# Four graph layers on one core: a root ahead of product copies, a later set of one-hots, own PSUM banks, one matmul for eight spill levels

**Trace summary.** The page is one execution under the profiler, slowest core; times in us unless marked ns, Lnnn a source line. Parts: engine busy times, 40 slices in busy tenths (PEclk is TensorE's granted clock), DMA queues, the critical chain, the costliest instruction groups (busy, mean ns, idle before and its releaser), DMA issues.

```text
span 948.1 us, 10617 instructions
## 1 busy us (share of the span) xinstructions
PE 459.5 (48%) x3759; PEld 393.3 (41%) x3772; DVE 493.6 (52%) x1706; ACT 248.5 (26%) x381; POOL 568.3 (60%) x648
## 2 busy tenths in 40 slices
PE   1545759839657836161708013222226014284757
PEld 0213428728657836161708012122226013284756
DVE  5648385796668450849493415344351025467261
ACT  5756665652013310101010102020202024333220
POOL 4204767377374017777777477777772777777740
PEclk9859979979787978576868555555556557596978
DMA  9999999862123012323232212222221222232210
GB/s 360 429 401 418 399 386 387 326 191 52 24 49 55 23 32 54 75 55 76 54 74 54 54 53 70 59 75 53 75 51 42 53 54 53 53 75 55 54 51 25
DMA packets 36473, 117.97 MB, mean 124 GB/s; under 512 B 10425, under 2 KB 22465, under 8 KB 32065
## 3 DMA queue, kind: packets, MB, share of 16 engines
q1 hardware_dynamic: 17664, 79.29, 21.2%
q0 software_dynamic: 18176, 37.76, 17.7%
q10 hardware_dynamic: 576, 0.20, 0.1%
HBM read 106.61 MB, written 10.60 MB: 124 GB/s over the span
## 4 chain that ended last, share of the span: by engine, by line
POOL 30%; PE 27%; DVE 19%; issue 12%; DMA 9%; ACT 3%; ACTq 0%; SPq 0%; DVEq 0%; POOLq 0%
POOL big L643 24%; PE bank L947 7%; DMA work<-in_adj_dram 6%; POOL work L643 6%; PE bank L1081 4%; PE bank L1042 3%; PE bank L980 3%; PE bank L1010 2%; DVE sel_mem L1523 2%; PE bank L957 2%; PE bank L866 2%; DMA big<-table,index 2%; DVE moments L1469 1%; DVE work L1538 1%; PE bank L1031 1%
## 5 line engine op out<-in xcount | busy, mean ns | idle before, releaser
L643 POOL DMA_INDIRECT big<-table,index x305 | 296.9, 973 | 178.1 <-issue 91.5
L643 POOL DMA_INDIRECT work<-table,index x239 | 230.1, 963 | 87.5 <-issue 72.6
L730 ACT ACTIVATE work<-work 128x4096 bf16<-128x4096 uint32 x32 | 115.7, 3615 | 71.1 <-DMA work<-in_adj_dram 41.6
L1042 PE MATMUL bank<-ranked,sel_mem 128*128 128x128 f32 x512 | 65.2, 295 | 86.6 <-DVE sel_mem L1523 86.6
L715 ACT ACTIVATE deviation<-variance 128x6 f32<-128x6 f32 (+2 forms) x32 | 6.6, 205 | 377.0 <-DVE variance L1474 377.0
L1042 PEld LDWEIGHTS bank<-ranked,sel_mem 128*128 128x128 f32 x512 | 64.4, 211 | 87.6 <-DVE sel_mem L1523 87.6
L866 PE MATMUL bank<-work,fold_w 128*128 128x512 bf16 x243 | 73.5, 453 | 1.0 <-issue 0.4
L1533 DVE TENSOR_REDUCE big<-big 128x128 f32<-128x256 f32 (+5 forms) x28 | 31.2, 1116 | 54.4 <-DMA big<-table,index 53.8
L925 PE MATMUL bank<-dst_parts,shifts_bf 128*128 128x3 bf16 x96 | 3.8, 167 | 110.2 <-DVE dst_parts L1169 110.2
L947 PE MATMUL bank<-big,shifts 128*128 128x128 f32 (+1 forms) x290 | 47.1, 327 | 16.2 <-ACT big L803 10.8
L1533 DVE TENSOR_REDUCE work<-work 128x128 f32<-128x256 f32 (+5 forms) x28 | 31.3, 1117 | 41.1 <-DMA work<-table,index 40.5
(11 more groups left out here) (252 smaller groups left out, 1018.6 us busy)
## 6 DMA issues: line engine op xcount, KB each, us to landing
work<-in_adj_dram SPq DMA_DIRECT2D x32, 2048.0 KB, 13.8
big<-table,index POOLq DMA_INDIRECT x305, 2.6
work<-table,index POOLq DMA_INDIRECT x239
table<-record SPq DMA_DIRECT2D x1, 2112.0 KB, 17.4
table<-ranked SPq DMA_DIRECT2D x8, 258.0 KB, 4.6
sel_mem<-in_x_dram SPq DMA_DIRECT2D x1, 2048.0 KB, 9.2
table<-work SPq DMA_DIRECT2D x4, 390.0 KB, 2.7
table<-record SPq DMA_DIRECT2D x4, 384.0 KB, 2.9
```

The source lines that it names most:

```text
L643: pool.indirect_dma_start(out=got[:, slot, :], out_offset=None, in_=table, in_offset=bass.IndirectOffsetOnAxis(ap=ap, axis=0)).then_inc(la ...
L730: nc.scalar.activation(mask_buf[t % 2], adj_buf[t % 3].bitcast(U32), ACT.Copy, accum_out=row_sum[:, t:t + 1]).then_inc(masked, 1)
L1042: last = mm(ps_own(c)[:, 0, :], sel32[:, t, ORDER[c] * P:(ORDER[c] + 1) * P], ranked[:, g * GT + t, 0:F], start=(t == 0), stop=(t == GT - 1))
```

**Starting point.**

| what | value |
|---|---|
| median of three runs (lowest to highest) | 950.44 us (947.89 to 951.87) |
| profiled execution: time, span | 950.15 us, 948.1 us |
| busy in the span: POOL, DVE, PE, ACT | 568.3, 493.6, 459.5, 248.5 us |
| chain that ended last: POOL, PE, DVE, issue, DMA, ACT | 30%, 27%, 19%, 12%, 9%, 3% |
| mean granted clock of PE | 0.728 of full |

**Task.**

```python
x = _layernorm(x + attention(adj, x, attn))            # layer 0: softmax over neighbours, alpha @ x
x = _layernorm(x + neighbour_max(x, adj))              # layer 1: maximum over neighbours, 0 if none
x = _layernorm(x + neighbour_max(x, adj))              # layer 2: the same
x = _layernorm(x + attention(adj, x @ W, a))           # layer 3: h = x @ W, softmax, alpha @ h
```

**Change tried.**

`FIRST` goes from 4 to 6: the gathers keep their order, but only chunks 6 and 7 and the two packed slots count for set p; chunks 4 and 5 (one run of maxima) go to set a, and with them the maximum of one spill level more. In layer 2, ScalarE (ACT) takes the square root of a group's late part ahead of the copies of the early part's product. In layer 3, `turn_rows3(3)` moves from behind group 1 to behind group 2's `weigh`. Eight spill levels that share a slot and a chunk are added by one matmul with the sum of their matrices, made once on DVE. The totals of the last group's two parts get PSUM banks of their own.

```diff
+JOINED = list(range(1, 9))
...
-FIRST = 4
+FIRST = 6
...
+LAST_EARLY = len(BATCHES) - 2
...
-        def ps_total(c, n=1, late=False):
-
-            if late:
-                return banks[0][:, c * F:(c + n) * F]
+        def ps_total(b, c, n=1):
+
+            layer, g, lo, hi = BATCHES[b]
+            if hi == CUT:
+                return banks[4 if layer else 0][:, c * F:(c + n) * F]
             at = AT[c]
-            return ps_totals[at // 4][:, (at % 4) * F:(at % 4 + n) * F]
+            bank = [banks[0], banks[1]] if b == LAST_EARLY else ps_totals
+            return bank[at // 4][:, (at % 4) * F:(at % 4 + n) * F]
...
                         if j == 0:
                             normalise(2, g, j, lo, hi)
-                        else:
-                            root(2, g, j, lo, hi)
                         n = g * HALVES + j + 1
...
                         last.then_inc(x3t_copied, 1)
+                        if j == 0:
+                            root(2, g, 1, 0, CUT)
                         act.wait_ge(h_made, n)
...
-                if b and (layer == 0 or hi == GT):
+                if b and hi == GT and b != LAST_EARLY:
                     pe.wait_ge(totals_read, b)
+                elif b > LAST_EARLY:
+                    pe.wait_ge(totals_read, LAST_EARLY)
...
-                        spilled = [i for i in range(NSPILL) if spill_chunk(SPILL[i][0]) == c]
+                        spilled = [i for i in range(NSPILL) if spill_chunk(SPILL[i][0]) == c and i not in JOINED[1:]]
                         for i in spilled:
-                            last = mm(ps_total(c), to_row[:, i, :], got[:, PACK_SLOT + SPILL[i][2], 0:F], start=False,
+                            rows_to = joined_rows[:, :] if i in JOINED else to_row[:, i, :]
+                            last = mm(ps_total(b, c), rows_to, got[:, PACK_SLOT + SPILL[i][2], 0:F], start=False,
...
-                low, = [i for i in LOW_SPILLS if spill_chunk(SPILL[i][0]) < FIRST]
-                merge_spill(low).then_inc(unpack_free, 1)
+                for i in LOW_SPILLS:
+                    if spill_chunk(SPILL[i][0]) < FIRST:
+                        last = merge_spill(i)
+                        if i != LOW_SPILLS_LATE[-1]:
+                            do(last)
+                last.then_inc(unpack_free, 1)
...
+                    if step == "join_rows":
+                        dve.wait_ge(pool_made, POOL_MADE)
+                        V.tensor_reduce(joined_rows[:, :], to_row[:, JOINED[0]:JOINED[-1] + 1, :].rearrange("p i r -> p r i"), AX.X, ALU.add).then_inc(joined_made, 1)
...
+                    if g == 2:
+                        turn_rows3(G - 1)
                     add_totals(b)
...
                     if g < 2:
                         turn_rows3(g)
-                    if g == 1:
-                        turn_rows3(G - 1)
```

More of the change, by code:

```diff
@@ L45 @@
 NSPILL = len(SPILL)
+JOINED = list(range(1, 9))
+assert {(b, k > 6) for k, _, b, _ in SPILL[1:9]} == {(1, True)}
 NPACK = 2
@@ L87 @@
 LOW_SPILLS = [i for i, (k, _, _, _) in enumerate(SPILL) if k < DIRECT]
+LOW_SPILLS_LATE = [i for i in LOW_SPILLS if spill_chunk(SPILL[i][0]) < FIRST]
 assert [SPILL[i][0] for i in TOP_RUN] == list(range(DIRECT, SLOTS)) and TOP_RUN == list(range(len(TOP_RUN)))
@@ L111 @@
 TOPS = [b for b in BATCHES if b[3] == GT]
+LAST_EARLY = len(BATCHES) - 2
 STEPS = {0: 15, 1: 7, 2: 7, 3: 16}
-DVE_AFTER = {3: ["half_decode0"], 7: ["rest_decode0", "classes0"], 8: ["rank0"], 9: ["index0", "lone_a0"], 10: ["turn0"], 11: ["lone_b0"], 12: ["pack0"], 14: ["lone_d0"],
+DVE_AFTER = {3: ["half_decode0"], 7: ["rest_decode0", "classes0"], 8: ["rank0"], 9: ["index0", "lone_a0"], 10: ["turn0"], 11: ["lone_b0"], 12: ["pack0"], 13: ["join_rows0"], 14: ["lone_d0"],
              15: ["decode1", "classes1"], 16: ["rank1"], 17: ["index1", "lone_a1"], 18: ["lone_b1", "score0"], 19: ["weigh0"], 20: ["pack1"],
@@ L196, in split_in, with split_from @@
             return got[:, 0:GT, 0:F], flat.rearrange("p (i c f) -> p i c f", i=PARTS, c=GT)
+        def split_from(b, first, end):
+            bank, at = (banks[0], first - AT[0]) if BATCHES[b][3] == CUT else (ps_totals[first // 4], first % 4)
+            return bank[:, at * F:(at + end - first) * F].rearrange("p (c f) -> p c f", f=F)
         def gat(layer, g, width):
@@ L215, in gnn_kernel @@
         to_row = sb("to_row", [P, NSPILL, P], F32)
+        joined_rows = sb("joined_rows", [P, P], F32)
         a3_cols = sb("a3_cols", [P, 2], F32)
@@ L359, in gnn_kernel @@
         searched = sem("searched")
+        joined_made = sem("joined_made")
         attn_loaded = sem("attn_loaded")
@@ L704, in split @@
                 for first, end in SPANS[lo, hi]:
-                    last = nc.scalar.copy(parts[:, 0, first:end, :],
-                                          ps_totals[first // 4][:, (first % 4) * F:(first % 4 + end - first) * F].rearrange("p (c f) -> p c f", f=F))
+                    last = nc.scalar.copy(parts[:, 0, first:end, :], split_from(b, first, end))
                 last.then_inc(split_high, 1)
@@ L930, in sums @@
                 layer, g, lo, hi = BATCHES[b]
-                hi_all = hi
                 got = gat(layer, g, width)
-                if b and (layer == 0 or hi == GT):
+                if b and hi == GT and b != LAST_EARLY:
                     pe.wait_ge(totals_read, b)
+                elif b > LAST_EARLY:
+                    pe.wait_ge(totals_read, LAST_EARLY)
                 def add_runs(lo, hi, before):
@@ L943, in add_runs @@
                         opens = (first, end) in (runs(lo, hi)[0], (3, 4)) if lo else whole is None and first == 1
-                        late = layer > 0 and hi_all < GT
                         closes = first == 0 and layer > 0
                         for k in range(depth):
-                            last = mm(ps_total(first, n, late), ident[:, :], rows[:, :, k, :], start=(opens and k == 0), stop=(closes and k == depth - 1))
+                            last = mm(ps_total(b, first, n), ident[:, :], rows[:, :, k, :], start=(opens and k == 0), stop=(closes and k == depth - 1))
                     return last
@@ L952, in sums @@
                     add_runs(CUT, GT, 0)
+                    if layer == 0 and g == 0:
+                        pe.wait_ge(joined_made, 1)
                     pe.wait_ge(weighted, (layer // 3) * G + g + 1)
                     for c in reversed(SPILLED):
-                        spilled = [i for i in range(NSPILL) if spill_chunk(SPILL[i][0]) == c]
+                        spilled = [i for i in range(NSPILL) if spill_chunk(SPILL[i][0]) == c and i not in JOINED[1:]]
                         for i in spilled:
-                            last = mm(ps_total(c), to_row[:, i, :], got[:, PACK_SLOT + SPILL[i][2], 0:F], start=False,
+                            rows_to = joined_rows[:, :] if i in JOINED else to_row[:, i, :]
+                            last = mm(ps_total(b, c), rows_to, got[:, PACK_SLOT + SPILL[i][2], 0:F], start=False,
                                       stop=((c == SPILLED[1] or lo > 0 and c == SPILLED[0]) and i == spilled[-1]))
@@ L963, in sums @@
                         pe.wait_ge(misc_read, lone_at[g])
-                        last = mm(ps_total(0), ident[0:LONES, :], lone[:, g % 2, :], start=False, stop=True)
+                        last = mm(ps_total(b, 0), ident[0:LONES, :], lone[:, g % 2, :], start=False, stop=True)
                 last.then_inc(totals_ready, 1)
@@ L1427, in split_rows @@
                 for first, end in SPANS[lo, hi]:
-                    total = ps_totals[first // 4][:, (first % 4) * F:(first % 4 + end - first) * F].rearrange("p (c f) -> p c f", f=F)
-                    last = V.tensor_tensor(rest32[:, first:end, :], total, parts[:, 0, first:end, :], ALU.subtract)
+                    last = V.tensor_tensor(rest32[:, first:end, :], split_from(b, first, end), parts[:, 0, first:end, :], ALU.subtract)
                     if end != SPANS[lo, hi][-1][1]:
@@ L1456, in add_totals @@
                         own = y if c == 0 else own_of[3]
-                        last = V.tensor_tensor(y[:, at, 0:F], ps_total(c, n, hi < GT).rearrange("p (c f) -> p c f", f=F), own[:, at, 0:F], ALU.add)
+                        last = V.tensor_tensor(y[:, at, 0:F], ps_total(b, c, n).rearrange("p (c f) -> p c f", f=F), own[:, at, 0:F], ALU.add)
                         if (c, n) != ((4, 4) if hi == GT else (1, 1)):
@@ L1572, in _ @@
                 for step, g in steps_after(DVE_AFTER, t):
-                    if step == "half_decode":
+                    if step == "join_rows":
+                        dve.wait_ge(pool_made, POOL_MADE)
+                        V.tensor_reduce(joined_rows[:, :], to_row[:, JOINED[0]:JOINED[-1] + 1, :].rearrange("p i r -> p r i"), AX.X, ALU.add).then_inc(joined_made, 1)
+                    elif step == "half_decode":
                         decode(g, 0, HT)
```

**Outcome.** The edit saved 0.98% of the run time.

The changed kernel takes 940.85 us (median of four, 939.6 to 941.53) against 950.18 us before, a ratio of 0.9902 with a 95% interval of 0.9878 to 0.9925. The forecast was 947.1 us. The profiled execution's span goes from 948.1 to 939.8 us.

The account below looks back on a forecast made before the run. GpSimd's gathers were taken to bound most of layers 1 to 3, PE and DVE the layers' tails. 950.4 - 1.6 (layer 3's group 2 totals earlier) - 1.6 (its group 3) = 947.1 us, range 943.0 to 951.5.

Parts of the forecast that it names:

- the step that failed: Layer 0's groups 2 and 3: seven matmuls fewer, 3.1 us less; layer 3's group 3: another 1.6 us less.
- Layer 1's loss: Layer 1, three groups: maxima of chunks 4 and 5 come behind the spills, about 1.75 us each, 5.2 more.
- Layer 2's gain: Layer 2's last group: earlier spills (about 1 us) and no wait for the late root; last table write 2.9 us sooner.
- The one-hots behind group 2's weights: Layer 3: most of the gain goes back; group 2's totals about 1.6 us earlier, with 0.8 from earlier gathers in it.
- The PSUM banks: Totals of the last group's two parts: the new banks free waits that do not end last.

**Why the forecast had the direction and a third of the size.**

The main cause of the measured 9.3 us is the joined matmul, one in place of eight, for eight spill levels. With it alone the kernel takes 936.82 us against 949.72; with everything but it, 950.75 us. The rest of the change cancels out: in that last kernel layer 1 is 5.9 us longer, layers 2 and 3 are 3.5 and 2.2 us shorter.

- **The joined matmul, the step that failed.** It turns the 24 PE pieces of a group's twelve spill matmuls into 10. The forecast put this saving on the chain of waits for groups 2 and 3 of layer 0 alone, 3.1 us, and once more for group 3 of layer 3: three times about 1.6 us, 4.7 us. The size of one saving was right (2.68 to 1.12 us). The count in layer 0 was wrong: it lies on the chain in all four groups there, and layer 0 became 6.4 us shorter. Why groups 0 and 1 were left out, the forecast does not say. The four sums of layer 0 in the changed kernel with all twelve spill matmuls (chain of waits: start us, us, engine, tile, line, pieces):

```profile
150.83 2.68 PE bank L971 x24
217.30 2.68 PE bank L971 x24
274.84 2.68 PE bank L971 x24
312.31 2.68 PE bank L971 x24
```

  With the joined matmul these pieces end 1.2, 3.0 and 4.5 us earlier in groups 0, 1 and 2 (at 152.30, 216.96 and 273.06 us), and the layer ends 6.4 us earlier (339.89 for 346.28), 0.7 us of it because the first 26 pieces of group 3's sums, the same work, took 5.16 for 5.88 us. So groups 0 and 1 each add their share. The chain of the kernel before holds the 24 pieces seven times. Besides layer 0's groups 2 and 3 (at 274.80 and 312.31 us) these are layer 0's groups 0 and 1 and layer 3's groups 1 to 3; the row of 155.73 us, in the first of these places, is the search of the next rows:

```profile
150.70 2.68 PE bank L957 x24
...
155.73 1.67 PE bank L866 x7
...
217.06 2.68 PE bank L957 x24
...
831.89 2.68 PE bank L957 x24
890.16 2.68 PE bank L957 x24
917.04 2.68 PE bank L957 x24
```

  Groups 0 and 1 are summed while the rows are still searched. Windows of the kernel before around these two sums (busy us of PE, its weight loads, DVE, ACT and POOL, then PE's clock, DMA share, GB/s):

```profile
120.00:170.00 50.00, 41.02 (x346) 29.28 (x352) 36.52 (x149) 29.34 (x21) 36.47 (x36) 0.86 1.00 386
...
200.00:240.00 40.00, 33.83 (x311) 27.32 (x314) 30.35 (x129) 13.96 (x13) 28.47 (x27) 0.87 0.28 55
```

  PE is busy for 41 of 50 and 34 of 40 us, and the next search waits for it on the chain, in the first window with the DMA engines wholly busy beside it. Seven times 1.56 us are 10.9 us. The page of before says it in one figure: line L957 has 2% of the chain, 19 us, and the change removes 14 of its 24 pieces. With the joined matmul alone the kernel gained 12.9 us. Inside the change the joined matmul gives 9.9 us, 940.85 for 950.75; there two of layer 3's three places are hidden (below), and five times 1.56 us are 7.8. Both gains are about 2 us above their count. The traces show PE's clock at work in this (last section), but not whether it gives as much each time.
- **Layer 1's loss: right.** Forecast 5.2 us for maxima that used to run while DVE waited for PE. Measured 5.9 us with all but the joined matmul in, 6.0 in the changed kernel; with chunks 4 and 5 counted in set p again layer 1 is 5.5 us shorter, and the kernel takes 934.41 us, 6.4 less than the changed one.
- **Layer 2's gain: right in sum, a little small.** Forecast 2.9 us, about 1 of it by the smaller set p and the rest by the earlier root of the last group; measured 3.6 in the changed kernel. DVE waits 0.27 us for the late root instead of 4.94. Without the smaller set p, layer 2 is 2.7 us longer and only 0.9 us shorter than before. By these runs most of the gain is the smaller set p's, but layer 2 of unchanged code took 191.65 and 193.02 us in two profiles, and the root alone was not tried: how the gain divides is not shown.
- **The one-hots behind group 2's weights: right in kind.** The forecast said that most of the gain goes back, since `weigh` ends behind `bring_home` and the 10.62 us then stand ahead of the totals. They do, and with the shorter sums they cost more than they free: put back behind group 1, group 2's totals come 3.4 us earlier, 2.1 of it from the one-hots (0.2 is an earlier start of layer 3, 1.1 a faster `bring_home`), and the kernel takes 939.4 us, which the interval does not tell from 940.85.
- **Why the joined matmul gives less inside the change than alone.** Alone it takes 6.5 us off layer 3, in the changed kernel 1.5 (195.90 against 197.36 us without it). In layer 3's group 1 the saving is lost because group 2 now waits for its gathers: DVE is idle 5.87 us until they land at 855.68. Group 2's is lost because DVE still makes one-hots when the sums are done: they end at 883.1 us, the one-hots let the totals start at 888.59. Only group 3's is left.
- **The PSUM banks: right.** They were said to free waits that do not end last; without the joined matmul layer 0 takes 346.28 us for 346.33. In layer 3 the banks were not tried by themselves.

So the sum of the forecast was -3.1 +5.2 -2.9 -2.4 = -3.2 us by layer (but for rounding its step from 950.4 to 947.1 us), and the spans show -6.4 +6.0 -3.6 -4.3 = -8.3 us. Layer 0's missing 3.3 us are the larger part of the 5.1 us that were missed. Layer 3 was forecast at about 1.6 us for group 3's sums and 0.8 for the one-hots, and shows 1.5 and 2.2, with 0.6 more in the last product and output; in the 2.2 the one-hots and the new banks are not told apart.

**What to carry to other kernels.**

Where a piece of work recurs, count its places on the whole chain of waits, or take the share of its line on the chain times the part that is removed, before going through the places one by one; here the line's 2% of the span times 14/24 gives some 11 us at once. It is an estimate: other work can take the place of what is removed, as in layer 3 of the changed kernel.

The Trainium skill (Perfetto Trace Analysis, "Identifying the Most-Contended Engine") says to optimize the engine with the highest occupancy first, with TensorE judged by its weight loads or by the share of its peak rate and not by its matmuls' busy time. Over the whole span that is POOL here (60%, PE's weight loads 41%), and its busy time hardly changed, 568.3 us before and 565.4 after; the net gain came from PE. The same page ("Optimization Strategy") adds that this engine can change over time; in the two windows above PE's matmuls are busy longest (41.02 and 33.83 us), its weight loads (29.28 and 27.32) less than DVE (36.52 and 30.35). In this kernel of many stages the chain of waits told what a busy share over the whole span did not.

Here work that an engine did while it would have waited anyway cost nothing, and moved behind that wait it cost its time in full: layer 1's maxima (5.9 us over three groups) show it, and layer 3's one-hots in part.

**What the runs showed of the hardware that had not been expected.**

The granted clock of PE makes executions of the same code differ by about as much as a part of the change. The changed kernel and the one with the one-hots put back have the same instructions up to layer 3, yet their layer 0 ends at 339.89 and 337.52 us. Of these 2.4 us, 1.1 lie in PE's matmuls that put group 1 back in order, and 0.5 and 0.4 in the first 26 pieces of the sums of groups 2 and 3 (5.89 for 5.40 us and 5.16 for 4.77). Windows over the first of these (length, busy us of PE, its weight loads, DVE, ACT and POOL, then PE's granted clock, DMA share, GB/s), the changed kernel first:

```profile
249.00:252.00 3.00, 2.89 (x37) 2.89 (x38) 1.77 (x19) 0.00 (x0) 2.39 (x3) 0.50 0.21 45
252.00:255.00 3.00, 3.00 (x31) 3.00 (x30) 0.00 (x0) 0.00 (x0) 2.09 (x4) 0.50 0.21 51
255.00:258.00 3.00, 2.95 (x58) 2.86 (x55) 0.01 (x1) 0.00 (x0) 2.39 (x3) 0.98 0.26 62
```

and the kernel with the one-hots put back:

```profile
249.00:252.00 3.00, 3.00 (x39) 3.00 (x40) 1.66 (x17) 0.00 (x0) 2.28 (x3) 0.50 0.23 45
252.00:255.00 3.00, 3.00 (x51) 3.00 (x50) 0.00 (x0) 0.00 (x0) 2.19 (x3) 0.90 0.26 51
```

Both begin at 0.50, the 1.2 GHz level, after 13 us in which PE had been busy for 4.5 and 4.4 us; the one rises to 2.4 GHz early in the second stretch, the other only at the third. The same 96 matmuls take 8.22 and 7.09 us. The Trainium skill (TensorE: Matmul & The Clock Gate, "What's actually happening") says that the throttled state is the default and that activity releases it; these rows agree with that. In layer 1 the 128 matmuls of one group's own rows take between 15.94 and 17.41 us in the changed kernel and between 16.29 and 17.48 us with the one-hots put back, and layer 1 takes 194.5 and 196.5 us. Of the 12.9 us of the joined matmul alone, an estimated 2 us in layer 0 and 1 us in layer 3 are of this kind; whether the shorter sums bring the earlier rise about or it fell so by chance was not tried.
